# ScalarE's row copies and row-hat steps in a deformable-convolution sampling loop: together in taps 4 and 5, or one piece per tap

## The chip, the cores and the metric

The kernel runs on one core of a Trainium2 chip. The metric is device time in microseconds (us) of one execution of the whole program; the time before is a median of three runs.

## The reference, cut to what matters

The program is a chain of blocks on an input of 16 images, 64 channels and 32x32 positions: a linear attention block, a modulated deformable convolution, attention, a gated expert block, attention and a routed expert block. The change is in the deformable convolution. It takes, for each of 4 channel groups and 9 taps, offsets and a mask from an ordinary convolution, samples the image bilinearly at the displaced positions and contracts with a weight:

```
py = hh - PAD + ki + dy          # px the same, with kj and dx
y0, x0 = floor(py), floor(px); wy, wx = py - y0, px - x0
v = gather(y0, x0)*(1-wy)*(1-wx) + gather(y0, x0+1)*(1-wy)*wx
  + gather(y0+1, x0)*wy*(1-wx)   + gather(y0+1, x0+1)*wy*wx
v = v * m
out = einsum('ogck,bgckhw->bohw', wr, v);  x = x + relu(out)
```

## The kernel before, in words

`sampling_phase` does the bilinear sampling without gathers. A weight `max(0, 1 - |distance|)` (a "hat") is built for every source column (`hat_x`, ScalarE, from distances that TensorE spreads into `ps_x`) and for the five source rows around every position (`hat_y`). TensorE multiplies the column hats with a window of source rows, and VectorE multiplies the result with the row hats and sums over the five rows.

The work goes in **passes** (q), one per image here: 16 of them run in a loop whose body holds two (`par` 0 and 1), and buffers of the two alternate. A pass has 9 **taps** (k, 0 to 8), and a tap has 4 **units** (u, 0 to 35 over the pass). The engines meet by semaphores alone:

- TensorE, per unit (`taps`, L989): 32 matmuls `dcn_ps_t<-dcn_win,dcn_hat_x` into one of two PSUM buffers. Every even tap from 2 on, behind its third and fourth unit, it also turns two taps' results (`turn`, L1002, halves h = 0 and 1) into the single buffer `ps_v`; half 1 must wait until ScalarE has copied half 0 out of `ps_v`. Odd taps multiply these copies with the weights (`output`, L1012). In each tap's first two units it spreads the next tap's column distances (`spread`, L975, one per half). At tap 1 it turns the finished image of the pass before (`finish`, L1020).
- VectorE, per unit: the product `dcn_prod` (`weigh`, L902) and the sum over rows `dcn_val` (`add_rows`, L911).
- ScalarE, per tap (`one` of `block.scalar`): the next tap's column hats, two halves of Abs (L843) and Relu (L845); in even taps two copies of `ps_v` (`copy_val`, L858); at tap 1 the Relu of the finished image (`finished`, L863). Besides these it does for the next pass, in this pass: `row_hats` in tap 4, an Abs (L850) and a Relu (L852) over 128x1440; and `windows` in tap 5, a register load of the pass's row shift (L829), waits, and four copies (L835) of 32 partitions x 608 each from `rows` to `win`. TensorE needs that `win` at unit 0 of the next pass.
- GpSimd: the next pass's row distances (`distances`, L771), as soon as VectorE has done the last product of the pass before, and the mask on the row hats (`masked`, L778), once ScalarE's Relu of them is done.
- SyncE: the source rows (`dcn_rows`, L787) and the parts of the column offsets, loaded into two buffers each, pass by pass.

An engine executes its instructions in the order in which the code issues them, so a ScalarE copy of `ps_v` that is written behind `windows` runs behind it.

Of the kernel before, what the change touches and what calls it, by code (L numbers as in the profile page):

```python
# [16 lines left out]
NIMG, C, H, W = 16, 64, 32, 32  # L17
# [13 lines left out]
def wait_apart(eng, sem, value, carrier):  # L31


    eng.wait_ge(sem, value)
    eng.sem_inc(carrier, 1)


def wait_above(eng, sem, value):

    if not isinstance(value, int) or value > 0:  # L40
        eng.wait_ge(sem, value)
# [3 lines left out]
GRP, CG = 4, C // 4  # L45
# [5 lines left out]
WIN = 1 + 2 * REACH  # L51
TAPS2 = (K2 + 1) // 2
PADR = 1 + REACH
XROWS = H + 2 * PADR
# [615 lines left out]
def sampling_phase(nc, tag, consts, w_dcn, image_of, image_before, shift_of, drop, same, last_before, turns, dy, mask, dx_parts,  # L670
# [23 lines left out]
    UNITS = QUARTERS * K2  # L694
    SPAN = WIN * C // 2
    ROOM = 256
    with ExitStack() as ctx:
        def sb(name, shape, dt=F32):
            return ctx.enter_context(nc.sbuf_tensor(f"{tag}_{name}", shape, dt))

        def sem(name):
            spent.append(ctx.enter_context(nc.semaphore(f"{tag}_{name}")))
            return spent[-1]
# [4 lines left out]
        rows = [sb(f"rows{i}", [P, XALL, CG]) for i in range(2)]  # L708
        win = [sb(f"win{i}", [P, 2, CG, XROWS]) for i in range(2)]
        hat_y = [sb(f"hat_y{i}", [P, K2 * NBLK * GRP, WIN]) for i in range(2)]  # L710
# [17 lines left out]
        s_rows = [sem(f"rows{i}") for i in range(2)]  # L728
        s_win = sem("win")
# [4 lines left out]
        s_taps = sem("taps")  # L734
# [9 lines left out]
        FREE = {s_taps: 1, s_prod: 2, s_val: 3, s_v_ps: 3, s_valT: 3, s_out: 2, s_fin: 1, s_fin_ps: 1}  # L744
# [3 lines left out]
        def passes(eng, one):  # L748

            n = eng.value_load(turns[0:1, 0:1], min_val=NIMG // 2, max_val=MAXPASS // 2)  # L750
            with eng.Fori(0, n) as j:
                for par in range(2):
                    one(2 * j + par, j, par)
            return n

        def entry(q):
            return slice(q, q + 1) if isinstance(q, int) else bass.ds(q, 1)
# [22 lines left out]
        @block.sync  # L780
        def _(sp):
            def load(q, par, done):

                im = sp.value_load(image_of[0:1, entry(q)], min_val=0, max_val=NIMG - 1)
                wait_above(sp, s_win, done)
                src = rows_dram[bass.ds(im, 1)]
                sp.dma_start(rows[par][:, YTOP:YTOP + H, :], src.rearrange("n g x y c -> (n g x) y c")).then_inc(s_rows[par], 16)  # L787
                wait_above(sp, s_x_ps, 2 * K2 * done)
                for s in range(N_PARTS):
                    sp.dma_start(parts[par][s * NOFF:(s + 1) * NOFF, :],  # L790
                                 dx_parts[bass.ds(im, 1), s].rearrange("n i l -> (n i) l")).then_inc(s_parts[par], 16)

            sp.wait_ge(s_zero, 1)
            for par in range(2):
                sp.dma_start(parts[par][N_PARTS * NOFF:N_PARTS * NOFF + 1, :], column16[:]).then_inc(s_edge, 16)
            load(0, 0, 0)
            load(1, 1, 0)
            n = sp.value_load(turns[0:1, 0:1], min_val=NIMG // 2, max_val=MAXPASS // 2)
            with sp.Fori(1, n) as j:
                for par in range(2):  # L800
                    load(2 * j + par, par, 2 * j + par - 1)
            load(2 * n, 0, 2 * n)
            wait_apart(sp, s_rows[0], 16 * (n + 1), s_carrier)
            wait_apart(sp, s_parts[0], 16 * N_PARTS * (n + 1), s_carrier)
# [19 lines left out]

        @block.scalar
        def _(act):
            def windows(q, j, par):

                sh = act.value_load(shift_of[0:1, entry(q)], min_val=0, max_val=SHIFTS - 1)  # L829
                act.wait_ge(s_rows[par], 16 * (j + 1))  # L830
                wait_above(act, s_taps, UNITS * (q - 1) + FREE[s_taps])
                for g in range(GRP):
                    own = slice(g * W, g * W + W)
                    src = rows[par][own, bass.ds(sh * WIN, XROWS), :].rearrange("p y c -> p c y")
                    last = act.copy(win[par][own, g % 2, :, :], src)  # L835
                last.then_inc(s_win, 1)

            def column_hats(k, K, pk, h):

                half = hat_x[pk][:, h * HALF:(h + 1) * HALF]  # L840
                act.wait_ge(s_x_ps, 2 * K + h + 1)
                wait_above(act, s_taps, QUARTERS * (K - 1) + FREE[s_taps])
                act.activation(half, ps_x[h][:], ACT.Abs, bias=bias_x[:, k % 3:k % 3 + 1]).then_inc(s_dist, 1)  # L843
                act.wait_ge(s_dist, 2 * K + h + 1)
                act.activation(half, half, ACT.Relu, scale=-1.0, bias=ones[:, 0:1]).then_inc(s_hat_x, 1)  # L845

            def row_hats(q, par):
                flat = hat_y[par][:].rearrange("p n r -> p (n r)")
                act.wait_ge(s_dist_y, q + 1)
                act.activation(flat, flat, ACT.Abs).then_inc(s_abs_y, 1)  # L850
                act.wait_ge(s_abs_y, q + 1)
                act.activation(flat, flat, ACT.Relu, scale=-1.0, bias=ones[:, 0:1]).then_inc(s_raw_y, 1)  # L852

            def copy_val(t, T, h):
                two = min(2, K2 - 2 * t) * C
                act.wait_ge(s_v_ps, 2 * T + h + 1 + FREE[s_v_ps])
                act.wait_ge(s_out, T + FREE[s_out])
                act.copy(valT[h][0:two, :], ps_v[0:two, :]).then_inc(s_valT, 1)  # L858

            def finished(q):  # L860
                wait_apart(act, s_acc, q + 1, s_carrier)
                wait_apart(act, s_fin_ps, q + FREE[s_fin_ps], s_carrier)
                act.activation(fin[:], acc[:], ACT.Relu, scale=last_before[:, entry(q)]).then_inc(s_fin, 1)  # L863

            def one(q, j, par):
                for k in range(K2):
                    K = K2 * q + k
                    for h in range(2):
                        column_hats((k + 1) % K2, K + 1, (K2 * par + k + 1) % 2, h)
                    if k == 0:  # L870
                        for h in range(2):
                            copy_val(TAPS2 - 1, TAPS2 * q - 1, h)
                    if k == 1:
                        finished(q)
                    if k % 2 == 0 and k > 0:
                        for h in range(2):
                            copy_val(k // 2 - 1, TAPS2 * q + k // 2 - 1, h)
                    if k == 5:
                        windows(q + 1, j + par, 1 - par)
                    if k == 4:  # L880
                        row_hats(q + 1, 1 - par)

            act.wait_ge(s_zero, 1)
            windows(0, 0, 0)
            row_hats(0, 0)
            for h in range(2):
                column_hats(0, 0, 0, h)
            n = passes(act, one)
            for h in range(2):
                copy_val(TAPS2 - 1, TAPS2 * (2 * n) - 1, h)  # L890
            finished(2 * n)
# [1841 lines left out]
```

## Time and profile before

| what | value |
|---|---|
| median of 3 runs (lowest, highest) | 4206.25 us (4204.6, 4208.65) |
| the profiled execution's own time | 4199.12 us |
| its span in the profile | 4197.3 us |
| busy: TensorE, VectorE, ScalarE, GpSimd | 3074.1, 2565.3, 1619.0, 1421.4 us |
| the sampling's matmuls (L989) | 376.6 to 1418.4 us of the span |

The span is the time from the first to the last instruction of the profiled execution; busy time is summed over all of it. The sampling loop is about a quarter of it, and no other phase runs beside it.

### The profile page before, as it was taken

Reading aid. Unit: us, or ns where it says so; the run is one execution under the profiler, and the core shown is the slowest. Engines: PE = TensorE matmul, PEld = TensorE weight load, DVE = VectorE, ACT = ScalarE, POOL = GpSimd, SP = SyncE. Lnnn points to the kernel's source line nnn. Section 1 sums busy time; section 2 is a strip of 40 time slices with the busy share of each in tenths; the row PEclk is TensorE's granted clock in tenths of the full one; section 3 lists DMA queues with packets and bytes.
Section 4 is the critical chain, followed back from the end, with each engine's and each line's share of the span. In section 5 each row is a group of like instructions: output and inputs, shape, how many; then the busy total and the mean of one; then the engine's idle time right before and its main releaser. Section 6 shows DMA issues by size and latency. Waiting matters only on the chain. (4 is left out here: it accounts for less than half of the span.)

```text
span 4197.3 us, 85953 instructions
## 1 busy us (share of the span) xinstructions
PE 3074.1 (73%) x30776; PEld 1472.5 (35%) x30921; DVE 2565.3 (61%) x4225; ACT 1619.0 (39%) x2419; POOL 1421.4 (34%) x1212
## 2 busy tenths in 40 slices
PE   5994777777777589996321699999983988954485
PEld 3442444444444233343321122222221333343353
DVE  4775888887888656665433244444444888864364
ACT  1223565655656344442000244444431444410232
POOL 0001000100001056664777211111116776138674
PEclk9997899998999799996555899999995999965797
DMA  1113000000000000000110111111110000010113
GB/s 42 43 42 119 12 10 10 12 8 12 12 8 8 5 1 0 0 1 19 39 33 34 33 34 37 35 36 37 34 32 20 20 18 18 5 22 19 27 40 100
DMA packets 216451, 109.04 MB, mean 26 GB/s; under 512 B 188874, under 2 KB 192239, under 8 KB 216152
## 3 DMA queue, kind: packets, MB, share of 16 engines
q1 hardware_dynamic: 187624, 70.81, 6.9%
q0 software_dynamic: 28528, 34.01, 2.7%
q8 instruction: 217, 3.56, 0.4%
q14 instruction: 82, 0.67, 0.1%
HBM read 56.75 MB, written 51.02 MB: 26 GB/s over the span
## 5 line engine op out<-in xcount | busy, mean ns | idle before, releaser
L2192 DVE TENSOR_TENSOR l2e_h<-l2e_act,l2e_ps 114x512 f32<-114x512 f32 x432 | 297.2, 688 | 513.8 <-ACT l2e_act L2166 513.8
L989 PE MATMUL dcn_ps_t<-dcn_win,dcn_hat_x 64*32 64x160 f32 x18496 | 520.6, 336 | 106.0 <-DVE dcn_prod L902 78.9
L902 DVE TENSOR_TENSOR dcn_prod<-dcn_ps_t,dcn_hat_y 128x640 f32<-128x640 f32 x578 | 472.5, 817 | 169.6 <-PE dcn_ps_t L989 168.8
L2217 PE MATMUL l2e_ps<-l2e_xT,l2e_wi 64*114 64x512 f32 x1728 | 466.4, 631 | 0.7 <-ACT l2e_xT L2154 0.7
L911 DVE TENSOR_REDUCE dcn_val<-dcn_prod 128x128 f32<-128x640 f32 x577 | 466.7, 809 | 0.0
L989 PEld LDWEIGHTS dcn_ps_t<-dcn_win,dcn_hat_x 64*32 64x32 f32 x18496 | 312.4, 111 | 275.0 <-issue 266.1
L2166 ACT ACTIVATE l2e_act<-l2e_ps 114x512 f32<-114x512 f32 x432 | 257.9, 597 | 375.4 <-PE l2e_ps L2217 375.4
L1228 POOL DMA_INDIRECT l3a_got<-l_y_table,l3a_idx x256 | 278.7, 1089 | 104.6 <-issue 76.2
L843 ACT ACTIVATE dcn_hat_x<-dcn_ps_x,k_bias_x 128x512 f32<-128x512 f32 x290 | 197.6, 681 | 251.6 <-remote 237.1
L1795 POOL DMA_INDIRECT l_x_table<-l2d_put_x,l2d_idx x256 | 260.6, 1018 | 81.6 <-issue 81.6
L1320 DVE TENSOR_REDUCE l2a_negmax<-l2a_ps_m 128x1 bf16<-128x1024 f32 x128 | 156.9, 1225 | 177.4 <-PE l2a_ps_m L1493 177.4
L2228 PE MATMUL l2e_ps_y<-l2e_h,l2e_wo 114*64 114x512 f32 x864 | 233.1, 618 | 41.8 <-DVE l2e_h L2192 41.8
L2143 POOL COPY l2e_wi<-l_w_in 128x684 f32 x72 | 54.5, 757 | 568.6 <-PE l2e_ps L2217 560.9
L778 POOL TENSOR_TENSOR dcn_hat_y<-dcn_hat_y,mask 128x1440 f32<-128x1440 f32 x16 | 43.9, 2744 | 579.0 <-ACT dcn_hat_y L852 579.0
L845 ACT ACTIVATE dcn_hat_x<-dcn_hat_x,k_ones 128x512 f32<-128x512 f32 x290 | 209.6, 723 | 9.5
L2217 PEld LDWEIGHTS l2e_ps<-l2e_xT,l2e_wi 64*114 64x114 f32 x1728 | 126.7, 174 | 237.5 <-issue 157.5
L1320 DVE TENSOR_REDUCE l3a_negmax<-l3a_ps_m 128x1 bf16<-128x1024 f32 x128 | 156.8, 1225 | 67.9 <-PE l3a_ps_m L1493 67.3
L2364 POOL DMA_INDIRECT l_y_by_token<-l3e_y,l3e_idx x160 | 164.7, 1029 | 69.6 <-issue 49.5
L566 PE MATMUL front_ps_c<-front_yp,w_om 128*108 128x512 f32 x384 | 187.4, 620 | 0.0
L1209 POOL TENSOR_TENSOR l2a_both<-l2a_both,l2a_probs 128x1024 f32<-128x1024 f32 x64 | 156.5, 2446 | 42.7 <-ACT l2a_probs L1420 39.0
L1420 ACT ACTIVATE l3a_probs<-l3a_ps_s 128x1024 f32<-128x1024 f32 x128 | 131.9, 1030 | 45.8 <-PE l3a_ps_s L1516 45.8
L1420 ACT ACTIVATE l2a_probs<-l2a_ps_s 128x1024 f32<-128x1024 f32 x128 | 131.3, 1026 | 42.8 <-PE l2a_ps_s L1516 42.2
(430 smaller groups left out, 5499.8 us busy)
## 6 DMA issues: line engine op xcount, KB each, us to landing
l2e_x<-l_x_table SPq DMA_DIRECT2D x144, 128.0 KB, 2.3
l_y_table<-l2e_y SPq DMA_DIRECT2D x72, 128.0 KB, 1.9
l_x_table<-dcn_zeros POOLq DMA_DIRECT2D x12, 512.0 KB, 9.5
l3e_x<-l_x_table SPq DMA_DIRECT2D x40, 132.0 KB, 2.3
dcn_rows<-rows_by_column SPq DMA_DIRECT2D x17, 256.0 KB, 2.6
front_xin<-in_x_dram SPq DMA_DIRECT2D x8, 512.0 KB, 4.1
rows_by_column<-front_yT SPq DMA_DIRECT2D x32, 128.0 KB, 2.1
l_y_by_token<-dcn_zeros POOLq DMA_DIRECT2D x8, 512.0 KB, 19.1
```

The lines of the kernel that those rows point to most:

```text
L845: act.activation(half, half, ACT.Relu, scale=-1.0, bias=ones[:, 0:1]).then_inc(s_hat_x, 1)
L902: dve.tensor_tensor(prod[u % 3][:].rearrange("p a (g c y) -> p a g c y", g=2, c=CG), got.rearrange("p a (g c y) -> p a g c y", g=2, c=CG), ...
L911: dve.tensor_reduce(val[pt][:, 2 * j:2 * j + 2, k % 2, :].rearrange("p b (r s) -> p r b s", r=2), prod[u % 3][:].rearrange("p (r b) (s y) ...
L989: last = pe.matmul(ps_t[u % 2][t * W:(t + 1) * W, r, b * ROOM:b * ROOM + SPAN], hat_x[pk][own, at * W:(at + 1) * W], win[par][own, :, :, a ...
L1228: pool.indirect_dma_start(got[mod][:, b, k, :], None, table, bass.IndirectOffsetOnAxis(ap=idx[mod][:, b, k:k + 1], axis=0)).then_inc(s_got ...
L1320: dve.tensor_reduce(negmax[mod][:, i:i + 1], flat(ps_m[:]), AX.X, ALU.max, negate=True).then_inc(s_m, 1)
L1420: act.activation(flat(probs[v % BUFS][:]), flat(ps_s[v % 2][:]), ACT.Exp, scale=scale).then_inc(s_exp, 1)
L1795: pool.indirect_dma_start(table, bass.IndirectOffsetOnAxis(ap=idx[par][:, b, k:k + 1], axis=0), put_x[par][:, b, :], None, bounds_check=ta ...
L2166: act.activation(act1[c % 2][0:chunk, :], ps_1[c % 2][0:chunk, :], ACT.Silu).then_inc(s_act, 1)
L2192: dve.tensor_tensor(h[at][0:chunk, :], act1[c % 2][0:chunk, :], ps_3[c % 2][0:chunk, :], ALU.mult).then_inc(s_h, 1)
L2217: last = pe.matmul(ps[c % 2][0:chunk, :], wi[par][half, c * chunk:(c + 1) * chunk], xT[par][half, :], start=True, stop=True)
L2228: last = pe.matmul(ps_y[par][i * C:i * C + C, :], wo[par][0:chunk, c * C:(c + 1) * C], h[(par * n_chunks + c) % 4][0:chunk, :], start=(p = ...
```

## The change

`windows` is split: `window(q, j, par, g)` does one of the four copies, and taps 1, 3, 5 and 7 do one each. Each reads the row shift into a register again; the waits (for `rows` and for TensorE being done with the buffer) stand before the first alone, and `win` is announced behind the last. `row_hats` is split too: its Abs becomes `row_distances`, which stands in tap 2, and its Relu stays in tap 4. Ahead of the loop all pieces still stand together.

```diff
-            def windows(q, j, par):
+            def window(q, j, par, g):
+                own = slice(g * W, g * W + W)
                 sh = act.value_load(shift_of[0:1, entry(q)], min_val=0, max_val=SHIFTS - 1)
-                act.wait_ge(s_rows[par], 16 * (j + 1))
-                wait_above(act, s_taps, UNITS * (q - 1) + FREE[s_taps])
-                for g in range(GRP):
-                    own = slice(g * W, g * W + W)
-                    src = rows[par][own, bass.ds(sh * WIN, XROWS), :].rearrange("p y c -> p c y")
-                    last = act.copy(win[par][own, g % 2, :, :], src)
-                last.then_inc(s_win, 1)
+                if g == 0:
+                    act.wait_ge(s_rows[par], 16 * (j + 1))
+                    wait_above(act, s_taps, UNITS * (q - 1) + FREE[s_taps])
+                last = act.copy(win[par][own, g % 2, :, :], rows[par][own, bass.ds(sh * WIN, XROWS), :].rearrange("p y c -> p c y"))
+                if g == GRP - 1:
+                    last.then_inc(s_win, 1)
...
-            def row_hats(q, par):
+            def row_distances(q, par):
                 flat = hat_y[par][:].rearrange("p n r -> p (n r)")
                 act.wait_ge(s_dist_y, q + 1)
                 act.activation(flat, flat, ACT.Abs).then_inc(s_abs_y, 1)
+
+            def row_hats(q, par):
+                flat = hat_y[par][:].rearrange("p n r -> p (n r)")
                 act.wait_ge(s_abs_y, q + 1)
                 act.activation(flat, flat, ACT.Relu, scale=-1.0, bias=ones[:, 0:1]).then_inc(s_raw_y, 1)
...
-                    if k == 5:
-                        windows(q + 1, j + par, 1 - par)
+                    if k % 2 == 1:
+                        window(q + 1, j + par, 1 - par, k // 2)
+                    if k == 2:
+                        row_distances(q + 1, 1 - par)
                     if k == 4:
                         row_hats(q + 1, 1 - par)
```

On ScalarE in tap 5, before the change, the register load and the four copies stand between the second half of tap 6's column hats and the first wait of tap 7's (the pair of an `ISA` row and a `COPY` stands four times, the first two are shown):

```order
L845 ACTIVATE dcn_hat_x<-dcn_hat_x,k_ones 128x512 [waits dcn_dist]
L829 ISA
L829 TENSOR_LOAD shift_of
L829 ISA x2
L830 ISA
L41 ISA [waits dcn_rows1]
L835 ISA [waits dcn_taps]
L835 COPY dcn_win<-dcn_rows 32x608
L835 ISA
L835 COPY dcn_win<-dcn_rows 32x608
```

With the change, ScalarE at the same place:

```order
L845 ACTIVATE dcn_hat_x<-dcn_hat_x,k_ones 128x512 [waits dcn_dist]
L830 TENSOR_LOAD shift_of
L830 ISA x2
L834 ISA
L834 COPY dcn_win<-dcn_rows 32x608
L841 ISA
L41 ISA [waits dcn_x_ps]
L843 ACTIVATE dcn_hat_x<-dcn_ps_x,k_bias_x 128x512 [waits dcn_taps]
```

Three of the four copies have left tap 5, and one register load stands before each copy that is left in a tap.

On ScalarE from the end of tap 1 to tap 2's first column hats, before the change:

```order
L863 ACTIVATE dcn_fin<-dcn_acc,last_before 128x512
L841 ISA
L41 ISA [waits dcn_x_ps]
L843 ACTIVATE dcn_hat_x<-dcn_ps_x,k_bias_x 128x512 [waits dcn_taps]
```

With the change, the same place:

```order
L866 ACTIVATE dcn_fin<-dcn_acc,last_before 128x512
L830 ISA
L830 TENSOR_LOAD shift_of
L830 ISA x2
L832 ISA
L41 ISA [waits dcn_rows1]
L834 ISA [waits dcn_taps]
L834 COPY dcn_win<-dcn_rows 32x608
L841 ISA
L41 ISA [waits dcn_x_ps]
```

The first copy, with the waits for the rows and for the buffer, now stands behind the finished image's Relu and ahead of the wait for the next distances.

On ScalarE from the end of tap 2 to tap 3's first column hats (those of tap 4), with the change:

```order
L861 COPY dcn_valT<-dcn_ps_v 128x512 [waits dcn_out,dcn_v_ps]
L849 REGISTER_ALU
L850 ACTIVATE dcn_hat_y<-dcn_hat_y 128x1440 [waits dcn_dist_y]
L841 ISA
L41 ISA [waits dcn_x_ps]
L843 ACTIVATE dcn_hat_x<-dcn_ps_x,k_bias_x 128x512 [waits dcn_taps]
```

Before, the two rows in the middle (L849 and L850) stood at the end of tap 4, directly ahead of the Relu over 128x1440; that Relu alone is left there.

## Rows read from the trace of the kernel before

**Rows 1.** The page: busy time, share of the span and instructions of each engine.

```profile
PE 3074.1 (73%) x30776; PEld 1472.5 (35%) x30921; DVE 2565.3 (61%) x4225; ACT 1619.0 (39%) x2419; POOL 1421.4 (34%) x1212
```

**Rows 2.** Waits in the sampling, 376 to 1420 us: total, times, longest (us).

```profile
DVE dcn_prod L902 <- PE dcn_ps_t L989: 168.8, 131, 6.5
...
PE dcn_ps_v L1002 <- ACT dcn_valT L858: 58.3, 16, 4.0
...
PE dcn_ps_v L1020 <- ACT dcn_fin L863: 51.2, 16, 3.3
```

**Rows 3.** The group of row copies, 376 to 1420 us: busy us, mean ns | idle.

```profile
L835 ACT COPY dcn_win<-dcn_rows 32x608 f32 x64 | 79.7, 1246 | 3.8 <-issue 2.7
```

**Rows 4.** VectorE in order of time: start, duration [idle before]; first, fifth, sixteenth pass.

```profile
430.37 0.82 DVE L902 TENSOR_TENSOR dcn_prod<-dcn_ps_t,dcn_hat_y 128x640 f32<-128x640 f32 x1 [3.44 <-PE dcn_ps_t L989]
432.16 0.82 DVE L902 TENSOR_TENSOR dcn_prod<-dcn_ps_t,dcn_hat_y 128x640 f32<-128x640 f32 x1 [0.24 <-PE dcn_ps_t L989]
435.38 0.82 DVE L902 TENSOR_TENSOR dcn_prod<-dcn_ps_t,dcn_hat_y 128x640 f32<-128x640 f32 x1 [1.68 <-PE dcn_ps_t L989]
...
692.09 0.82 DVE L902 TENSOR_TENSOR dcn_prod<-dcn_ps_t,dcn_hat_y 128x640 f32<-128x640 f32 x1 [3.12 <-PE dcn_ps_t L989]
693.88 0.82 DVE L902 TENSOR_TENSOR dcn_prod<-dcn_ps_t,dcn_hat_y 128x640 f32<-128x640 f32 x1 [0.24 <-PE dcn_ps_t L989]
696.00 0.83 DVE L902 TENSOR_TENSOR dcn_prod<-dcn_ps_t,dcn_hat_y 128x640 f32<-128x640 f32 x1 [0.57 <-PE dcn_ps_t L989]
...
1405.74 0.82 DVE L902 TENSOR_TENSOR dcn_prod<-dcn_ps_t,dcn_hat_y 128x640 f32<-128x640 f32 x1 [3.50 <-PE dcn_ps_t L989]
1407.48 0.82 DVE L902 TENSOR_TENSOR dcn_prod<-dcn_ps_t,dcn_hat_y 128x640 f32<-128x640 f32 x1 [0.19 <-PE dcn_ps_t L989]
1409.58 0.82 DVE L902 TENSOR_TENSOR dcn_prod<-dcn_ps_t,dcn_hat_y 128x640 f32<-128x640 f32 x1 [0.54 <-PE dcn_ps_t L989]
```

**Rows 5.** TensorE in order of time, fifth pass, units 16, 24 and 27 and the turn.

```profile
669.45 0.86 PE L989 MATMUL dcn_ps_t<-dcn_win,dcn_hat_x 64*32 64x160 f32 x32 [0.46 <-DVE dcn_prod L902]
...
681.11 0.85 PE L989 MATMUL dcn_ps_t<-dcn_win,dcn_hat_x 64*32 64x160 f32 x32 [0.61 <-DVE dcn_prod L902]
...
685.48 0.84 PE L989 MATMUL dcn_ps_t<-dcn_win,dcn_hat_x 64*32 64x160 f32 x32
689.98 0.75 PE L1002 MATMUL dcn_ps_v<-k_ident,dcn_val 128*128 128x128 f32 x4 [3.66 <-ACT dcn_valT L858]
```

**Rows 6.** ScalarE in order of time, fifth pass, taps 1 to 8 (cut).

```profile
658.52 0.69 ACT L843 ACTIVATE dcn_hat_x<-dcn_ps_x,k_bias_x 128x512 f32<-128x512 f32 x1 [3.10 <-remote]
...
664.43 0.59 ACT L858 COPY dcn_valT<-dcn_ps_v 128x512 f32<-128x512 f32 x1 [0.81 <-PE dcn_ps_v L1002]
665.61 0.69 ACT L843 ACTIVATE dcn_hat_x<-dcn_ps_x,k_bias_x 128x512 f32<-128x512 f32 x1 [0.59 <-remote]
...
670.75 0.69 ACT L843 ACTIVATE dcn_hat_x<-dcn_ps_x,k_bias_x 128x512 f32<-128x512 f32 x1 [2.37 <-remote]
...
675.79 1.41 ACT L850 ACTIVATE dcn_hat_y<-dcn_hat_y 128x1440 f32<-128x1440 f32 x1
677.23 1.50 ACT L852 ACTIVATE dcn_hat_y<-dcn_hat_y,k_ones 128x1440 f32<-128x1440 f32 x1
...
681.53 5.04 ACT L835 COPY dcn_win<-dcn_rows 32x608 f32 x4
...
689.27 0.57 ACT L858 COPY dcn_valT<-dcn_ps_v 128x512 f32<-128x512 f32 x1
...
698.26 0.69 ACT L843 ACTIVATE dcn_hat_x<-dcn_ps_x,k_bias_x 128x512 f32<-128x512 f32 x1 [2.67 <-remote]
```

**Rows 7.** The register load's line, whole program: ScalarE's sequencer, ns min/median/max.

```profile
L829 ACTq TENSOR_LOAD <-shift_of x17: 274/280/489, 356.3 to 1394.3; - x17
```

**Rows 8.** GpSimd in order of time, fifth pass: the next pass's row distances.

```profile
637.21 2.72 POOL L771 TENSOR_TENSOR dcn_hat_y<-dy,dcn_bias_q 128x1440 f32<-128x1440 f32 x1 [0.18 <-POOL dcn_bias_q L769]
```

**Rows 9.** The line that loads source rows: from issue to landing.

```profile
DMA to landing us min/median/max: 2.5/2.6/7.7
```

More of the change, by code:

```diff
@@ L883, in _ @@
             act.wait_ge(s_zero, 1)
-            windows(0, 0, 0)
+            for g in range(GRP):
+                window(0, 0, 0, g)
+            row_distances(0, 0)
             row_hats(0, 0)
```

## The prediction

> **What bounds the kernel now.** The page's busy shares come first [rows 1]. Over the whole program TensorE is busy 73% and VectorE 61% of the span, but that is an average over phases with different limits and says nothing of the sampling. So the second view is the waits between 376 and 1420 us [rows 2]. VectorE waits there 168.8 us in total for TensorE's matmuls; otherwise it is at work, so in this phase VectorE sets the pace, and what is to be won is the time in which TensorE keeps it waiting. TensorE in turn shows two waits for ScalarE, 16 times each, which is once per pass: 58.3 us for the copies of `ps_v` (L858), and 51.2 us for the finished image (L863).
>
> The third view is VectorE in order of time [rows 4], to see where in a pass its idle time lies and to match it with TensorE's. In the fifth pass it idles 3.12, 0.24 and 0.57 us within six units, together 3.93 us, just behind the 3.66 us for which TensorE waits at 689.98 [rows 5]. The same group of three (two, where the middle one vanishes) stands once in each of the 16 passes. I added all of them: 5.36 us in the first pass (3.44 + 0.24 + 1.68), 4.23 us in the last (3.50 + 0.19 + 0.54), the lowest 3.90 us, in sum **67.8 us**. The rest of VectorE's waits, 168.8 - 67.8 = 101 us, lies elsewhere: behind the finished image at tap 1, and where a new turn of the loop begins.
>
> The fourth view, ScalarE in order of time [rows 6], shows why TensorE waits. Unit 27 begins at 685.48 and ends at 686.32 [rows 5]. Next on TensorE is the turn of half 1, which needs `ps_v` emptied of half 0. That copy starts on ScalarE only at 689.27, since it stands behind the row copies (681.53 to 686.57) and the four column-hat steps after them. The turn starts at 689.98, and VectorE, which is less than two units behind, runs dry. The chain began earlier: the Abs and Relu over 128x1440 (1.41 and 1.50 us) end at 678.73 and push everything behind them.
>
> **The change, part by part.** The work itself is the same: four copies of 1.25 us [rows 3], one Abs of 1.41 us, one Relu of 1.50 us [rows 6]. It moves, and three register loads per pass are added.
>
> What it takes away: in tap 5 one copy stands instead of four, and in tap 4 only the Relu. For each piece I ask when ScalarE reaches the next thing that TensorE needs, on the clock of the fifth pass. The pace is 681.11 - 669.45 = 11.66 us for eight units [rows 5], so 1.46 us a unit; unit 20 comes at 675.28. One row copy with its load takes 0.24 + 1.25 = 1.49 us (the 0.24 us is worked out below).
> - Tap 1, first copy. ScalarE has the finished image done at 658.52 - 3.10 = 655.42 and then waits for the next distances until 658.52 [rows 6]. The copy ends at 656.9: 1.6 us to spare. TensorE gets the finished image as early as before, since the copy is behind it.
> - Tap 2, Abs. The last copy of `ps_v` ends at 664.43 + 0.59 = 665.02, and the Abs at 666.4. Tap 4's column hats then start 0.8 us later than 665.61. A half is 0.69 + 0.72 us, so half 0 is ready at 667.85; unit 16, which reads it, starts at 669.45 [rows 5]: 1.6 us to spare. This is the tightest place, and where a new stall would show first.
> - Tap 3, second copy. ScalarE idled 2.37 us ahead of 670.75 [rows 6]. Of these 0.8 + 1.49 = 2.3 are now used. If it were late, tap 5's hats would be, but they are ready at 672.2 for unit 20 at 675.28: 3.1 us to spare.
> - Tap 4, Relu alone. It ends at about 675.9 + 1.5 = 677.4; half 0 of tap 6's hats is ready at 678.8, for unit 24 at 681.11: 2.3 us to spare, where before there was 1.05.
> - Tap 5, third copy. It ends near 681.7, and tap 7's hats can begin when unit 24 is through and the distances are spread (about 682.3). So ScalarE is idle when TensorE finishes the turn of half 0 near 685.5, copies it at once, and TensorE goes on behind unit 27 without a wait.
> - Tap 7, fourth copy. ScalarE idled 2.67 us ahead of 698.26 [rows 6]; 1.2 us are left. `win` is then complete more than two units ahead of the next pass's first unit.
>
> So all three idles of VectorE close, 67.8 us. The two short ones go with the long one: they are the units in which TensorE, behind after its wait, catches up. No instruction of VectorE is added, and before the stall VectorE ran without gaps, so a closed gap shortens the pass by its length.
>
> What it adds: 3 x 16 = 48 register loads in the loop. The load itself is 280 ns in the median, 489 ns at most [rows 7]. What it costs the engine is less, since it runs in the sequencer while the Relu ahead of it is still computing: the 16 groups of copies had 3.8 us of idle time ahead of them in all [rows 3], 0.24 us each. That is the price used above. In the loop it comes out of the spare times, so the sum takes 0; with no cover at all 48 x 0.24 = 11.5 us would be lost, or 48 x 0.49 = 23.5 us by the longest load. Ahead of the loop three loads run under copies of 1.25 us: 0, at most 0.7 us.
>
> The Trainium skill speaks against many register loads: "DMA: Bandwidth & Descriptors", section "Latency and other measured facts", gives a `tensor_load` a floor of about 600 ns. Here the loads, from on-chip memory, took 280 ns [rows 7], so the trace does not bear the figure out for this kind. By the page, 48 uncovered loads would take 28.8 us off the gain (an estimate from its figure), and the sum would be a gain of 39 us.
>
> The waits that stand ahead of the first copy move from tap 5 to tap 1. Source rows land 2.6 us after their issue, 7.7 us at most [rows 9], and are issued a whole pass ahead: no wait. The Abs in tap 2 waits for GpSimd's distances, done at 637.21 + 2.72 = 639.93 [rows 8], 25 us before it comes to them: no wait either.
>
> **Sum.** The profiled execution took 4199.12 us, 1.8 us over its span of 4197.3. 4199.1 - 67.8 = 4131.3 us. The median shown is 7.1 us above that execution, so the forecast against it is 4206.25 - 67.8 = **4138.4 us**, 1.6% less. Nothing else runs beside the sampling, so the phases behind it simply begin earlier.
>
> **Rivals.**
> 1. *The loads are not covered.* For it: there is one before each copy, and at tap 3 almost no idle time is left. Against it: none of ScalarE's spare times is below 1 us counted to what TensorE needs. Price 11.5 us: 4206.25 - 56.3 = 4150 us.
> 2. *Half the stall comes back in other taps.* The spare time of 1.6 us at unit 16 holds for the fifth pass; in a pass where TensorE or the copies come 2 to 4 us later, VectorE would run dry at tap 4 instead of tap 6. With half of the 67.8 us lost again: 4172 us.
> 3. *No change.* Something else may stand directly behind the copy, so that the turn of half 1 is as late as now; the turn also needs VectorE's sums. Against it: VectorE ran without a gap up to the stall, so its sums were on time. 4206 us.
> 4. *Slower: the Abs in tap 2 holds ScalarE up.* It waits for GpSimd, and behind it are tap 4's column hats, without which TensorE can't start unit 16. To be slower by more than 0.2% (8.4 us, which is about what measurements of this kernel can tell from no change), it has to cost the 67.8 us and 8.4 more, 76.2 / 16 = 4.8 us a pass: GpSimd would have to end 25 + 1.6 + 4.8 = 31 us later than now. The trace shows it idle before and after its 2.72 us. With 5.5 us a pass the time would be 4226 us.
>
> **How the numbers follow.** Chances: all of the stall goes 77%, rival 1 7%, rival 2 7%, rival 3 5%, rival 4 4%. The likeliest gives 4138 us, with 4132 to 4146 for itself: some passes closing a little more, or one short idle staying in each (16 x 0.5 = 8 us). The range over the cases takes in rival 1 and part of rival 2: 4130 to 4162 us. Faster by over 0.2%: 77 + 7 + 7 = 91%; within 0.2%: 5%; slower: 4%.
>
> **What would show it.** TensorE's 58.3 us of waits at L1002 for the copies should be nearly gone, and VectorE's waits for the matmuls fall from 168.8 to about 101 us. The waits for the finished image (51.2 us) stay as they are. VectorE's idles of 3 us and more between tap 6 and tap 7 disappear; if rival 2 holds, new ones of 0.5 to 2 us stand at units 16 to 24, put down to column hats. Row copies become 64 single ones, with idle time ahead of each that costs nothing. The prediction is wrong if ScalarE, now in small pieces, is late at a place that I counted as spare, or if the order in which TensorE meets its waits makes the catching up cost something elsewhere.

## The result, and the profile after

The changed kernel took 4130.22 us (median of 4 runs, 4128.16 to 4131.47) where the kernel before took 4206.23: a ratio of 0.9818, with a 95% interval of 0.9801 to 0.9835. That is 76.0 us less. The forecast was 67.8 us less, a ratio of 0.9839, so the direction and the place were right, but the gain was larger: the time lies at the very low end of the range of 4130 to 4162 us, and the ratio just below it (0.9818; 4130 / 4206.25 is 0.9819). Two executions of the kernel before in a later series were slow ones (4892.19 and 8561.66 us) and stand in no median here.

The page's busy shares first; they answer to [rows 1]. TensorE and VectorE do the same work in a span that is 69.2 us shorter. The 145 matmuls that TensorE's line counts more are records that the profile of before lacks (it holds 145 of the 290 spreads of column distances), so TensorE's busy times can't be compared:

```profile
span 4128.1 us, 86251 instructions
...
PE 3112.8 (75%) x30921; PEld 1468.8 (36%) x30921; DVE 2559.7 (62%) x4225; ACT 1617.0 (39%) x2419; POOL 1421.6 (34%) x1212
```

The waits of the changed kernel between 376 and 1420 us (total us, times, longest) answer to [rows 2]. The loop now ends at 1356 us; of these three lines only the second has anything behind that in it:

```profile
DVE dcn_prod L909 <- PE dcn_ps_t L996: 101.4, 90, 6.4
...
PE dcn_ps_v L1027 <- ACT dcn_fin L866: 54.4, 17, 3.3
...
PE dcn_ps_v L1009 <- ACT dcn_valT L861: 2.7, 5, 0.6
```

VectorE waits 101.4 us for the matmuls instead of 168.8, just the remainder that the prediction had left. TensorE's wait for the copies of `ps_v` is down from 58.3 to 2.7 us. The wait for the finished image stays: 54.4 us over 17 images, one of them behind the loop, against 51.2 us over 16 in a window that cut that one off.

ScalarE in order of time in the fifth pass, taps 2 to 6, answers to [rows 6] (start, duration, engine, line [idle before]):

```profile
648.09 0.59 ACT L861 COPY dcn_valT<-dcn_ps_v 128x512 f32<-128x512 f32 x1 [0.81 <-PE dcn_ps_v L1009]
648.57 1.41 ACT L850 ACTIVATE dcn_hat_y<-dcn_hat_y 128x1440 f32<-128x1440 f32 x1
649.88 0.68 ACT L843 ACTIVATE dcn_hat_x<-dcn_ps_x,k_bias_x 128x512 f32<-128x512 f32 x1
...
652.66 1.25 ACT L834 COPY dcn_win<-dcn_rows 32x608 f32 x1
654.42 0.69 ACT L843 ACTIVATE dcn_hat_x<-dcn_ps_x,k_bias_x 128x512 f32<-128x512 f32 x1 [0.50 <-PE dcn_ps_x L982]
...
659.46 1.50 ACT L855 ACTIVATE dcn_hat_y<-dcn_hat_y,k_ones 128x1440 f32<-128x1440 f32 x1
...
663.65 1.23 ACT L834 COPY dcn_win<-dcn_rows 32x608 f32 x1
666.07 0.69 ACT L843 ACTIVATE dcn_hat_x<-dcn_ps_x,k_bias_x 128x512 f32<-128x512 f32 x1 [1.20 <-PE dcn_ps_x L982]
...
669.43 0.59 ACT L861 COPY dcn_valT<-dcn_ps_v 128x512 f32<-128x512 f32 x1 [0.56 <-PE dcn_ps_v L1009]
```

TensorE over the same stretch, units 16, 26, 27 and the two turns, answers to [rows 5]:

```profile
653.11 0.86 PE L996 MATMUL dcn_ps_t<-dcn_win,dcn_hat_x 64*32 64x160 f32 x32 [0.42 <-DVE dcn_prod L909]
...
667.68 1.05 PE L996 MATMUL dcn_ps_t<-dcn_win,dcn_hat_x 64*32 64x160 f32 x32 [0.29 <-DVE dcn_prod L909]
668.67 0.66 PE L1009 MATMUL dcn_ps_v<-k_ident,dcn_val 128*128 128x128 f32 x4
669.25 0.84 PE L996 MATMUL dcn_ps_t<-dcn_win,dcn_hat_x 64*32 64x160 f32 x32
670.16 0.63 PE L1009 MATMUL dcn_ps_v<-k_ident,dcn_val 128*128 128x128 f32 x4
```

The reader is to see two things. ScalarE is waiting, 0.56 us, when the turn of half 0 is done, and copies it at once; the turn of half 1 follows unit 27 without the 3.66 us of before. And ScalarE has idle time between the row copies of taps 3 and 5 and the column hats behind them (0.50 and 1.20 us), so nothing that was put into these taps is late. VectorE, which showed three idles here in every pass [rows 4], shows no idle row between 652.14 and 692.06 us in this pass.

One cost of the change is seen ahead of the loop, where the four pieces stand together and each loads the shift register anew:

```profile
369.32 1.21 ACT L834 COPY dcn_win<-dcn_rows 32x608 f32 x1 [42.65 <-DMA dcn_rows<-rows_by_column]
370.74 1.21 ACT L834 COPY dcn_win<-dcn_rows 32x608 f32 x1 [0.21 <-issue]
372.36 1.21 ACT L834 COPY dcn_win<-dcn_rows 32x608 f32 x1 [0.41 <-issue]
374.01 1.20 ACT L834 COPY dcn_win<-dcn_rows 32x608 f32 x1 [0.45 <-issue]
```

These gaps are 1.07 us, once in the program; the prediction had allowed 0.7 us at most.

### The profile page after: what moved, and what is told of

It is laid out like the page before. It is cut to its first block and busy times, and to the rows that moved or that the text cites. A ratio compares the mean times of both kernels' runs of the same rounds, so it can differ in the third digit from the quotient of the medians.

```text
span 4128.1 us, 86251 instructions
## 1 busy us (share of the span) xinstructions
PE 3112.8 (75%) x30921; PEld 1468.8 (36%) x30921; DVE 2559.7 (62%) x4225; ACT 1617.0 (39%) x2419; POOL 1421.6 (34%) x1212
## 5 line engine op out<-in xcount | busy, mean ns | idle before, releaser
L909 DVE TENSOR_TENSOR dcn_prod<-dcn_ps_t,dcn_hat_y 128x640 f32<-128x640 f32 x578 | 471.8, 816 | 101.9 <-PE dcn_ps_t L996 101.4
L982 PE MATMUL dcn_ps_x<-dcn_parts,k_sel_x 128*128 128x512 bf16 x290 | 118.8, 421 | 40.5 <-issue 32.5
```

What stands on the lines that cost most here:

```text
L909: dve.tensor_tensor(prod[u % 3][:].rearrange("p a (g c y) -> p a g c y", g=2, c=CG), got.rearrange("p a (g c y) -> p a g c y", g=2, c=CG), ...
```

## The experiments

All were timed beside runs of the kernel before, and each edit shown is one to the changed kernel. In the first four the question was how long the two kernels' loops are from execution to execution, and which of the moved pieces carries the gain.

**The two kernels again.** The source is unchanged in each of these.

> The kernel before, unchanged, to see a second profiled execution of it. The two profiles give 4199.1 - 4129.9 = 69.3 us for the change, the medians 76.0 us. Theory A (the size was off because the first profiled execution of before was about 7 us shorter than its median): the same time as before (ratio 1.000 within 0.002), and a span near 4204 us, with the 5 to 7 us more than 4197.3 inside the sampling loop, as longer idles of VectorE behind the row copies (mean 4.5 to 4.7 us a pass instead of 4.24). Theory B: the same time, but the 7 us lie outside the sampling, and the change is worth 68 to 71 us in the loop in any execution.

> The changed kernel, unchanged, timed on one chip with the kernels below. The loop is 71.1 us shorter in its first profile than in that of before (67.4 us of idle time, and 3 to 4 us because an instruction of VectorE that follows without a gap overlaps the one ahead of it by 0.08 us, which each of the 41 idles that went away cost on top). Theory A (that is all of the gain; the 76 us of the medians hold some us of scatter of four runs): 70 to 74 us faster than before. Theory B (the unprofiled executions of before wait longer than the profiled): 75 us or more.

> The kernel before once more, for a third profile of its sampling loop (from VectorE's first product to the last addition into the accumulator; 1045.9 and 1047.1 us so far, with 170.1 and 171.5 us of VectorE idle). Theory A (the loop's length varies by 1 to 3 us between executions, and the rest of the 76 us is that scatter): 1045 to 1049 us. Theory B (the first profiles were short ones): 1050 us or more.

> The changed kernel once more, for a third profile of its loop (974.8 and 972.0 us so far, 102.7 and 101.0 us of idle). Theory A: 971 to 976 us, so that the mean difference of three and three is 72 to 74 us. Theory B: outside of it.

The first timed 4201.96 us (11 runs), 0.9998 of before. The changed kernel again took 4127.77 us (5 runs) against 4204.28: a ratio of 0.9821, interval 0.9808 to 0.9835, 76.5 us less, more than the 70 to 74 us of theory A. That unprofiled executions of before wait longer than profiled ones (theory B) is not shown: the three profiled ones took 4202.7 us in the mean, all 47 of these series 4203.5 us in the median. The table adds up VectorE's rows of the loop in the three profiles of each kernel, from the start of its first product to that of the last addition into the accumulator: length of the loop, idle time and number of idles in it, the idle time at units 25 to 35, and the time of the whole execution.

```
                   loop us   idle us  idles  units 25-35   whole us
before             1045.9     170.1    131      67.8        4199.12
before, second     1047.1     171.5    132      67.3        4201.47
before, third      1049.8     174.2    132      70.2        4207.46
change              974.8     102.7     90       0.2        4129.86
change, second      972.0     101.0     91       0.0        4128.03
change, third       975.2     103.4     91       0.0        4130.70
```

The stall that the prediction named is there in every profile of before and gone in every one of the change. By the means, the loop is 1047.6 - 974.0 = 73.6 us shorter, of which 171.9 - 102.4 = 69.5 us are idle time. The third loop of before, 1049.8 us, falls between the bounds of the two theories, the third of the change within theory A's; executions of before differ by 4 us in the loop and by as much outside it (the whole less the loop is 3153.2, 3154.4 and 3157.7 us). The profiled execution on which the forecast was built was the shortest of the three. Of the theories of the second run of before neither holds as it stands: its stall was no longer than in the first profile (67.3 us, 4.2 a pass; the third shows 70.2 us), and the change is worth more in the loop than 68 to 71 us.

**Only the row copies spread.**

```diff
-                    if k == 2:
-                        row_distances(q + 1, 1 - par)
                     if k == 4:
+                        row_distances(q + 1, 1 - par)
                         row_hats(q + 1, 1 - par)
```

> Only the row copies are spread (taps 1, 3, 5, 7); Abs and Relu of the row hats stand together in tap 4 as before. Theory A (a budget): from the copies of ps_v in tap 4 (end 675.9) to the turn of half 0 in tap 6 (685.5) ScalarE has 9.6 us, 5.6 of them column hats, so 4.0 us for other work; what exceeds it comes out as a wait of TensorE. Here 2.9 + 1.5 = 4.4 us stand there, 0.4 over: 0 to 7 us slower than the changed kernel, 69 to 76 us faster than before. Theory B (each of the two pieces alone holds the copies up): half of the gain, 35 to 40 us faster than before.

It took 4128.24 us against 4202.69 (ratio 0.9826, 0.9812 to 0.984): 74.5 us faster than before, the time of the change. TensorE waits 1.0 us in all for the copies. Moving the Abs to tap 2 is not needed for the gain; theory B falls.

**Only the row hats split**, the four copies together in tap 5.

```diff
-                    if k % 2 == 1:
-                        window(q + 1, j + par, 1 - par, k // 2)
+                    if k == 5:
+                        for g in range(GRP):
+                            window(q + 1, j + par, 1 - par, g)
```

> Only the row hats are split (Abs in tap 2, Relu in tap 4); the four row copies stand together in tap 5, each with its own register load. Theory A (the budget of 4.0 us): 1.45 + 5.2 = 6.7 us stand there, 2.7 over instead of 4.0, so 1.4 us a pass are won: 20 to 25 us faster than before, with TensorE's wait for the copies near 2.2 us a pass instead of 3.66. Theory B: 35 to 40 us faster. If the row hats didn't matter: the time of before.

It took 4169.75 us (ratio 0.9916, 0.9902 to 0.993), 32.9 us faster than before, between the two theories in time. The wait came out as theory A had it: 35.4 us over 16 passes, 2.2 us each. TensorE in the fourth pass shows it, with the turn behind unit 27:

```profile
615.50 0.86 PE L997 MATMUL dcn_ps_t<-dcn_win,dcn_hat_x 64*32 64x160 f32 x32
618.70 0.72 PE L1010 MATMUL dcn_ps_v<-k_ident,dcn_val 128*128 128x128 f32 x4 [2.33 <-ACT dcn_valT L861]
619.34 1.32 PE L997 MATMUL dcn_ps_t<-dcn_win,dcn_hat_x 64*32 64x160 f32 x32
```

The unit behind this wait takes 1.32 us, against 0.86 us ahead of it. It is not so in each pass: in 6 of the 16 the first unit behind the wait takes 1.32 us, in 4 only the second, and in the other 6 both take 0.84 or 0.85 us. VectorE's idle time at units 25 to 35 was 38.2 us here, 2.8 us more than TensorE's waits and 29.6 us less than in the first profile of before, close to the time gained.

**One copy in tap 1, three in tap 5.**

```diff
-                    if k % 2 == 1:
-                        window(q + 1, j + par, 1 - par, k // 2)
+                    if k == 1:
+                        window(q + 1, j + par, 1 - par, 0)
+                    if k == 5:
+                        for g in range(1, GRP):
+                            window(q + 1, j + par, 1 - par, g)
```

> As the changed kernel, but one row copy in tap 1 and three in tap 5. Theory A (the budget of 4.0 us): 1.45 + 3.75 + 0.24 = 5.4 us stand there, 1.4 over: TensorE waits about 1.1 to 1.4 us a pass for the copies, 18 to 26 us slower than the changed kernel and 45 to 55 us faster than before. If waits only appear beyond a larger cover (VectorE's two units of lead): the time of the changed kernel.

It took 4132.32 us (ratio 0.9829, 0.9815 to 0.9843), 2 to 5 us above the change (4130.2 and 4127.8): a miss for the 18 to 26 us of theory A. TensorE did wait for the copies, 12.3 us over 16 passes:

```profile
608.21 0.63 PE L1012 MATMUL dcn_ps_v<-k_ident,dcn_val 128*128 128x128 f32 x4 [0.75 <-ACT dcn_valT L861]
608.76 0.84 PE L999 MATMUL dcn_ps_t<-dcn_win,dcn_hat_x 64*32 64x160 f32 x32
```

But VectorE idled only 0.6 us in all at units 25 to 35, so the 0.77 us a pass are hidden by the finished units that VectorE still had to work on, and the unit behind so short a wait takes 0.84 or 0.85 us in all 16 passes.

**The same, with both row-hat steps in tap 4**: the edit just shown, and `row_distances` moved from tap 2 to tap 4.

> One row copy in tap 1, three in tap 5, and both row-hat steps in tap 4. Two of these three pieces alone cost nothing (both row-hat steps in tap 4 with single copies: the time of the change; three copies in tap 5 with the Relu alone: within 4 us of it). Theory A (only the sum between two pairs of copies of ps_v counts, with 4.0 us free and about 1 us that VectorE's lead over the stall hides): 2.9 + 4.0 = 6.9 us stand there, TensorE waits 2.0 to 2.4 us a pass, and the time is 35 to 50 us above the change, close to that of the kernel with four copies in tap 5 and the Relu alone (6.5 us there). Theory B (one of the pieces is harmless whatever stands beside it): within 8 us of the change.

It took 4168.44 us (ratio 0.9919, 0.9905 to 0.9933), 40.7 us above the change as timed beside it: theory A. Two pieces that cost nothing apart (4128.2 and 4132.3 us) cost 36 us and more together. The table sets TensorE's wait for the copies, per pass, against what ScalarE does from the copies of `ps_v` in tap 4 to those in tap 6 besides column hats (busy time, with the idle time ahead of the row copies, mean of the 16 passes in each profile):

```
                               us between   TensorE waits   VectorE idles (units 25-35)
change                            2.8            0.2             0.0
copies spread, hats together      4.2            0.1             0.0
three copies, Relu alone          5.3            0.8             0.0
four copies, Relu alone           6.7            2.2             2.4
three copies, hats together       6.7            2.2             2.1
before                            8.1            3.6             4.2
```

From 5.3 us on the wait grows with the work, and 4.2 us still cost nothing; the free time is thus nearer to 4.5 than to the 4.0 us that was worked out. A wait of 0.8 us VectorE hides, one of 2.2 us it no longer does; what lies between was not run.

**Four register loads ahead of each copy.**

```diff
-                sh = act.value_load(shift_of[0:1, entry(q)], min_val=0, max_val=SHIFTS - 1)
+                for _ in range(4):
+                    sh = act.value_load(shift_of[0:1, entry(q)], min_val=0, max_val=SHIFTS - 1)
```

> As the changed kernel, with four register loads ahead of each row copy instead of one: 12 more in a pass, 192 more in the loop. Theory A (ScalarE has time to spare at every place where a copy stands): the loads cost ScalarE about 0.5 us each beyond the first, 1.5 us a copy, and are covered but for a part of that in tap 3, where 0.5 us of idle time was left: 0 to 12 us slower than the changed kernel. Rival 1 of the prediction (loads are on the path): at 0.24 us each 46 us slower, at 0.5 us each 96 us.

It took 4143.4 us (ratio 0.9858, 0.9843 to 0.9873), 15.6 us above the change. The loop grew little for 192 loads: 977.6 us, against 972.0 to 975.2 us in the three profiles of the change. At 0.24 us each it would be 46 us; rival 1 falls. The other 10 us stand ahead of the loop, where nothing covers them:

```profile
374.39 1.21 ACT L835 COPY dcn_win<-dcn_rows 32x608 f32 x1 [4.49 <-issue]
379.26 1.21 ACT L835 COPY dcn_win<-dcn_rows 32x608 f32 x1 [3.66 <-issue]
383.99 1.21 ACT L835 COPY dcn_win<-dcn_rows 32x608 f32 x1 [3.52 <-issue]
```

These gaps are 11.67 us against 1.07 us: 10.6 us for nine more loads, 1.2 us each. The 0.24 us that the prediction took for a load without cover was the price of one that is mostly covered.

**The next stall: the finished image turned later.** These two go on from the changed kernel; the first has `finish` behind unit 9, the second behind unit 8.

```diff
-                    if u == 7:
+                    if u == 9:
                         finish(q)
```

> As the changed kernel, but TensorE turns the finished image behind unit 9 instead of unit 7. The next stall in a pass is there: TensorE waits 3.2 us for ScalarE's Relu of the finished image (54.4 us in the sampling), and VectorE then idles about 2.1 + 0.3 us. Theory A: units 8 and 9 don't need that image, so TensorE does them while it waits; VectorE's idle time at tap 1 goes, 30 to 45 us faster than the changed kernel. Theory B (the wait only moves, since the turn of half 0 at unit 10 needs VectorE's addition of that image): within 10 us of the changed kernel, with TensorE waiting for the addition.

> As the changed kernel, with the finished image turned behind unit 8. TensorE reached the wait 3.2 us early behind unit 7; one unit of 0.85 us moved ahead leaves 2 us of the wait, but VectorE has one unit more to work on meanwhile. Theory A (VectorE's idle time there goes with each unit that it has ahead): VectorE idles 0.5 to 1 us a pass instead of 2.1, 15 to 28 us faster than the changed kernel. Theory B (the later addition of the image costs as much): within 8 us of it.

Behind unit 9: 4097.29 us (ratio to before 0.9749, 0.9736 to 0.9763), 30.5 us faster than the change timed beside it. Behind unit 8: 4109.72 us (0.9775, 0.9762 to 0.9788), 18.1 us less than the change of the other series. Both came out as their theory A had it. VectorE's idle time at units 7 to 14 fell from 44.1 to 21.6 us behind unit 8 and to 13.7 us behind unit 9. In the waits of the kernel with unit 9, the wait for the finished image is gone but for the one behind the loop, and that for VectorE's addition, 10.1 us in the change, has grown to 16.3 us, so a part of theory B holds as well:

```profile
PE dcn_ps_v L1009 <- DVE state L951: 16.3, 8, 2.1
...
PE dcn_ps_v L1027 <- ACT dcn_fin L866: 2.6, 1, 2.6
```

**The same with one register load in a pass**, at the first copy, kept for the other three.

```diff
-                sh = act.value_load(shift_of[0:1, entry(q)], min_val=0, max_val=SHIFTS - 1)
                 if g == 0:
+                    shift[0] = act.value_load(shift_of[0:1, entry(q)], min_val=0, max_val=SHIFTS - 1)
...
-                    if u == 7:
+                    if u == 9:
                         finish(q)
```

> The finished image turned behind unit 9, and the row shift read into its register once in a pass instead of ahead of each copy. Ahead of the loop the three added loads of the changed kernel left gaps of 0.21, 0.41 and 0.45 us between the four copies. Theory A (in the loop the loads are covered): 1 to 2 us faster than the kernel that only turns the image later (which was 30.5 us faster than the changed one), so 31 to 34 us faster than the changed kernel. If the loads still cost in the loop: 5 us and more on top.

It took 4091.27 us: ratio 0.9734, interval 0.9721 to 0.9747, 112.5 us less than the kernel before timed beside it, the fastest kernel here. Against the one with a load at each copy it is 6.0 us less, more than the 1 to 2 us expected, and on the side of loads that still cost something. Its loop is 933.3 us in the one profile, against 938.8 us. But the intervals of the two ratios overlap, the two ran in different series, and loops of one kernel differ by 3 to 4 us; so whether the loads cost some us in the loop stays open.

## Why the prediction was right and where it was wrong

- **The stall and its cause.** Right: VectorE's idles behind unit 27 went from 67.8 us to 0.2, TensorE's wait for the copies of `ps_v` from 58.3 to 2.7 us, and neither came back elsewhere: units 15 to 24 show 0.0, 0.2 and 0.8 us in the three profiles.
- **The places with time to spare.** Right that they suffice, and on the safe side in size: in the pass shown the idle time behind the row copy is 0.50 us in tap 3 and 1.20 us in tap 5, where about 0.1 and 0.6 us were worked out, and half 0 of tap 4's hats is ready at 651.3 for unit 16 at 653.1: 1.8 us, where 1.6 was worked out. One reading was loose: the three idles of a pass stand at units 28 to 30, within three units and not six.
- **"So a closed gap shortens the pass by its length."** This step failed. Two instructions of VectorE that follow each other without a gap overlap: product and sum take 0.81 us each, but a unit takes 1.46 us, so each starts 0.08 us before the other's end. In the kernel before, fifth pass, just ahead of the stall:

```profile
686.71 0.81 DVE L911 TENSOR_REDUCE dcn_val<-dcn_prod 128x128 f32<-128x640 f32 x1
687.44 0.81 DVE L902 TENSOR_TENSOR dcn_prod<-dcn_ps_t,dcn_hat_y 128x640 f32<-128x640 f32 x1
688.17 0.81 DVE L911 TENSOR_REDUCE dcn_val<-dcn_prod 128x128 f32<-128x640 f32 x1
```

  Where VectorE idles, this overlap is lost on top of the idle time. The loop less its idle time is 875.6 to 875.8 us in the three profiles of before (131 or 132 idles) and 871.0 to 872.1 us in those of the change (90 or 91): 4.1 us for 41 idles, 0.1 us each. Of the 4.1 us, 3.4 are overlap by the rows themselves, and most of the rest is that a product behind an idle takes 0.01 us longer. With 61 idles, in the fastest kernel, it is 868.2 us, again 0.1 us less for each idle that is gone. So the term of the sum that was put at 67.8 us measured 73.6 us: 1.7 us more idle time by the mean of three profiles, and 4.1 us that the idles cost on top of their length, which the prediction had put at nothing.
- **"The median shown is 7.1 us above that execution."** The offset was carried over as if every us of it stood outside the change; the third profile of before, at 4207.46 us, has 70.2 us of the stall. The three profiled executions of before and of the change differ by 4202.7 - 4129.5 = 73.2 us, the medians by 76.0 and 76.5. Over all executions of the two kernels here the medians are 4203.5 us (47 of them) and 4129.0 us (10), 74.5 us apart. The 1 to 3 us beyond the loop's 73.6 were not traced to a place; the interval of the ratio is 7 us to either side, so they are within what these runs can tell.
- **The row hats' part.** The prediction told of the Abs and the Relu as the beginning of the chain, which they are, but it didn't ask whether the copies alone would do. They do.
- **The register loads.** Covered in the loop but for some us at most (that part stays open), and ahead of it 1.07 us instead of at most 0.7; an uncovered load cost 1.2 us, not 0.24 to 0.49. The 600 ns that the Trainium skill gives as the floor of a `tensor_load` ("DMA: Bandwidth & Descriptors", "Latency and other measured facts") is above the 280 ns of the load itself [rows 7] and below that uncovered step.
- **The range.** Its low end, 4130 us, was set 8 us below the forecast with only "some passes closing a little more" behind it; the overlap was a term that makes the gain larger, and it could have been read from the trace of before: 0.81 + 0.81 us of work in 1.46 us.

## What to carry to other kernels

Work that an engine does in one piece can hold up a short step of its own that another engine waits for; what counts is all that stands between two such steps. Here spreading the longest piece over the steps was enough, and pieces that were harmless apart cost 36 us together. When idle time goes away, add the overlap of back-to-back instructions to it, and allow for the lead of the other engine, which can hide a short wait. After one stall is gone, look for the next in the same view: here a turn moved behind two units of independent work gave 30 us more.

## What the runs showed of the hardware that was not expected

- VectorE starts an instruction about 0.08 us before the one ahead of it has ended, when nothing holds it up; an idle period therefore cost 0.1 us more than its length (4.1 us for 41).
- Around TensorE's wait for the copies the granted clock fell, but not in every pass: with waits of 3.4 to 4.0 us (the kernel before) in all 16, with 2.0 to 2.4 us (four copies in tap 5) in 10 of 16, with 0.6 to 1.1 us (three copies in tap 5) in none. Where it fell, one or both of the next two units of 32 matmuls took up to 1.32 us; where it did not, the first took 0.84 or 0.85 us. In the fifth pass of the kernel before, the granted clock was 0.55 of full speed in the 3.5 us from 690.0, behind the wait, and 1.00 in the 5 us ahead of it, so the slow units there ran largely at the lower of the two levels, 1.2 GHz:

```profile
685.00:690.00 5.00, 1.33 (x37) 0.79 (x36) 3.98 (x6) 4.74 (x7) 0.00 (x0) 1.00 0.01 3
690.00:693.50 3.50, 3.03 (x68) 1.80 (x69) 1.41 (x2) 1.41 (x3) 0.00 (x0) 0.55 0.02 5
```

(stretch in us, its length, busy time and instructions of TensorE, its weight loads, VectorE, ScalarE and GpSimd, then the granted clock, DMA share and GB/s.)
- A register load on ScalarE's sequencer cost 1.2 us where nothing covered it, though the load itself shows 280 ns.
